# Two attention layers of a gated decoder: contexts and softmax denominators from one set of matmuls, output projected four steps later

## The chip, the cores and the metric

The kernel runs on one core of one Trainium2 chip. The metric is the device time of one execution in microseconds. The core has TensorE (PE, with its weight loads shown apart as PEld), VectorE (DVE), ScalarE (ACT), GpSimd (POOL), and SyncE (SP), which here only issues DMAs. Each engine works through its own list of instructions in the order in which it was written; an instruction that waits holds up all that stand behind it on its engine. Engines wait for each other by semaphores.

## The reference

Four layers work one after another on a state x of 32 batches of 128 tokens by 128 features. Each layer adds a gated cross attention to a context and a gated feed-forward part:

```python
x = x + tanh(g_xattn[0]) * L0_xattn(layernorm(x), ctx, ctx, key_mask, ...)
x = x + tanh(g_ffn[0]) * L0_ffn(layernorm(x), ...)
...
x = x + tanh(g_xattn[3]) * L3_xattn(layernorm(x), ctx, ctx, ...)
x = x + tanh(g_ffn[3]) * L3_ffn(layernorm(x), ...)
```

Only the attentions of layers 0 and 3 matter here. Both have 16 heads of 8 features:

```python
scores = einsum('bhqd,bhkd->bhqk', q, k) / sqrt(8)     # layer 0: masked keys get -1e9
attn = softmax(scores, axis=-1)
ctx = einsum('bhqk,bhkd->bhqd', attn, v)               # layer 3 sums this the same way
out = ctx @ Wo.T + bo
```

Queries, keys and values are linear in x and in the context. Layer 3 uses one small value matrix and one small output matrix for all heads.

## The kernel before

The program has eight stages, an attention and a feed-forward part for each layer. The attentions of layers 0, 2 and 3 come from one function, `attention_small`. Layer 2 calls it with `select=True` and takes its own branches; the change speaks of the branches for layers 0 and 3.

In these the loop runs over 32 batches, one per step b, software-pipelined by hand. Each engine has its own loop over b, and the order of the calls in it is the order of the work; no scheduler decides. Scores are made twice. `direct` makes them with queries on the partitions, for two halves of eight heads (pair 0 and 1), and VectorE takes the maximum of each (`maximum`). GpSimd splits the negated maxima into three bf16 parts (`split_max`), TensorE turns them (`turn_shift`), ScalarE copies them from PSUM (`copy_shift`). `crosswise` makes the scores again with keys on the partitions, into the one PSUM buffer `turned`; `shifts` adds the maxima to it there, and `exponents` takes the exponential on ScalarE and writes `probs` to SBUF. As `turned` holds eight heads, the second half can be made only when the exponential of the first has read it, and the other way round. In layer 0 `masks` adds the key mask by two more matmuls.

With `probs` of both halves, `contexts` makes the weighted values by 16 matmuls (16 heads, four at a time in four column groups of the array, padded to 32 columns each), and `sums` makes the softmax denominators by 16 more with a block of ones as the stationary operand, half a step later. Each f32 matmul shows as two instructions. Both results lie in the PSUM bank `heads[b % 2]`, which also holds the turned maxima. `normalise_heads` on VectorE takes the reciprocal of the denominators and multiplies; `project_out` multiplies by the output matrix into the same bank, and `add_result` adds it to x, two steps after the batch's own; `statistics` follows.

Beside that, every fourth step and its neighbours hold the fills for a group of four batches: TensorE makes keys, values, transposed inputs and queries, ScalarE copies and splits them, GpSimd does the rest of the splitting, and SP's queue replicates the parts over partitions (16 DMAs of 128 KB in a group). The fills of keys and of transposed inputs stand at the start of a step, those of queries and values between `shifts(b + 1, 0)` and `contexts(b)`. After the last group ten steps have no fills.

The order in a step of the loops, from the two engines of which the change speaks most:

```python
# PE                                   # ACT
direct(b + AHEAD, 0)                   exponents(b, 1)
crosswise(b, 1)                        copy_shift(b + 1)
masks(b + AHEAD, 0, b)                 exponents(b + 1, 0)
shifts(b, 1)
sums(b - 1)
turn_shift(b + 1)
direct(b + AHEAD, 1)
crosswise(b + 1, 0)
masks(b + AHEAD, 1, b + 1)
shifts(b + 1, 0)
contexts(b)
project_out(b - 1)
```

## Time and profile before

| | us |
|---|---|
| median of 3 runs | 1780.34 (1778.96 to 1781.08) |
| span of the profiled execution | 1775.3 |
| what lies around the span (median less span) | 5.0 |
| TensorE busy in the span | 1625.8 (92%) |
| VectorE | 1092.4 (62%) |
| ScalarE | 924.1 (52%) |
| GpSimd | 547.2 (31%) |

Attention of layer 0 runs from about 37 to 225 us of the span, that of layer 3 from about 1464 to 1649 us. The table's shares are averages over eight stages with different limits, so the two stages are read by their own rows. In a row of the timeline the first number is the start and the second the length in us; where several instructions are merged, x tells how many; a bracket at the end gives the idle time before it and what ended it.

### The profile page before, as it was taken

The numbers are of one execution on the slowest core, as the hardware profiler recorded it, in microseconds if no ns is written. First come the engines' busy times: TensorE is split into PE (matmuls) and PEld (weight loads), VectorE is DVE, ScalarE is ACT, GpSimd is POOL, SyncE is SP. The second block draws the span as 40 slices with busy tenths as digits, with TensorE's granted clock in tenths as the row PEclk, the third lists the DMA queues.
The fourth block names the chain that finished last, engine by engine and source line by source line (L and its number), as shares of the span: only waits on it lengthen the run. The fifth ranks groups of instructions, "written<-read, shape, count | busy, mean of one in ns | idle before, by whom it ended". The sixth has DMA issues, their size and how long they took to land. (4 is left out here: it accounts for less than half of the span.)

```text
span 1775.3 us, 50142 instructions
## 1 busy us (share of the span) xinstructions
PE 1625.8 (92%) x19432; PEld 1110.8 (63%) x19432; DVE 1092.4 (62%) x2384; ACT 924.1 (52%) x2277; POOL 547.2 (31%) x968
## 2 busy tenths in 40 slices
PE   3999989899999999987987799979999978999898
PEld 1666654577777777764775456646777755666454
DVE  4677767566666666645156788862223236778686
ACT  3666526455656565533444566534334346665354
POOL 3455309333333332310211345300000015543672
PEclk9999999999999999989999899979999999999999
DMA  7433040000000000010103434110000035330000
GB/s 180 124 103 97 4 122 1 10 7 5 7 8 5 8 8 5 2 48 0 48 0 81 115 104 116 31 37 1 1 0 0 0 79 150 100 91 18 7 19 25
DMA packets 103135, 78.25 MB, mean 44 GB/s; under 512 B 17168, under 2 KB 99856, under 8 KB 102928
## 3 DMA queue, kind: packets, MB, share of 16 engines
q1 hardware_dynamic: 96032, 73.03, 15.4%
q10 hardware_dynamic: 6896, 2.32, 0.7%
q8 instruction: 147, 2.41, 0.6%
q14 instruction: 60, 0.49, 0.1%
HBM read 22.88 MB, written 2.10 MB: 14 GB/s over the span
## 5 line engine op out<-in xcount | busy, mean ns | idle before, releaser
L990 DVE TENSOR_REDUCE neg_max<-scores 128x8 f32<-128x1024 f32 x192 | 233.8, 1219 | 72.5 <-PE scores L649 33.2
L2068 POOL TENSOR_TENSOR probs<-probs,inverse 128x512 f32<-128x512 f32 x128 | 133.3, 1041 | 315.2 <-DVE inverse L2273 315.0
L2207 ACT ACTIVATE probs<-scores,neg_max 128x128 f32<-128x128 f32 x512 | 180.7, 388 | 5.3 <-DVE neg_max L2265 5.3
L872 ACT ACTIVATE probs<-turned 128x1024 bf16<-128x1024 f32 (+1 forms) x128 | 131.1, 1024 | 85.8 <-PE turned L672 85.7
L1726 ACT ACTIVATE hidden_f<-hb_f,b_f 128x512 f32<-128x512 f32 x128 | 88.0, 687 | 128.8 <-PE hb_f L1672 128.5
L1681 PEld LDWEIGHTS yb_f<-w_f,hidden_f 128*128 128x128 f32 x1024 | 119.2, 192 | 14.8 <-issue 14.8
L2198 ACT ACTIVATE heads_t<-heads 128x512 f32<-128x512 f32 x64 | 38.2, 597 | 166.8 <-PE heads L2133 166.8
L489 POOL TENSOR_TENSOR k_all<-k_all,k_parts 128x512 f32<-128x512 f32 x24 | 27.8, 1158 | 312.9 <-ACT k_parts L798 312.9
L1681 PE MATMUL yb_f<-w_f,hidden_f 128*128 128x128 f32 x1024 | 119.3, 275 | 0.0
L2207 ACT ACTIVATION_READ_ACCUMULATOR probs<-scores,neg_max 128x1 f32 x512 | 116.9, 228 | 0.0
L1672 PE MATMUL hb_f<-xn_all_f,w_f 128*128 (+1 forms) x256 | 116.8, 600 | 0.0
L1751 DVE TENSOR_TENSOR y_sum_f<-yb_f,b_f 128x512 f32<-128x512 f32 x32 | 22.1, 692 | 150.5 <-PE yb_f L1681 150.5
L2265 DVE TENSOR_REDUCE neg_max<-scores 128x8 f32<-128x1024 f32 x64 | 78.2, 1222 | 35.0 <-PE scores L2117 35.0
L997 DVE RECIPROCAL inverse<-heads 128x128 f32<-128x128 f32 x96 | 91.0, 947 | 11.1 <-PE heads L712 8.7
L872 ACT ACTIVATE probs<-turned,key_cols 128x1024 f32<-128x1024 f32 x64 | 71.3, 1115 | 35.1 <-PE turned L672 35.1
L1871 PE MATMUL conv_f<-conv_weights_or_copies,xq_t_f 128*128 128x512 f32 x192 | 87.9, 593 | 0.3 <-ACT xq_t_f L1907 0.3
L2258 DVE COPY probs_t<-scores 128x512 f32<-128x512 f32 x128 | 81.8, 680 | 2.4 <-PE scores L2158 2.4
L2145 PEld LDWEIGHTS y_ps<-y_weights_or_value_parts,heads_t 128*128 128x128 f32 x512 | 68.3, 195 | 21.0 <-ACT heads_t L2198 19.1
L511 POOL CAST spread<-neg_max 128x16 bf16<-128x16 f32 x96 | 26.9, 280 | 175.6 <-issue 156.7
L672 PE MATMUL turned<-shift,ones_b 32*128 32x512 bf16 x384 | 75.6, 390 | 4.8 <-ACT shift L879 0.7
L1672 PEld LDWEIGHTS hb_f<-xn_all_f,w_f 128*128 128x128 f32 x256 | 46.9, 193 | 47.4 <-issue 47.4
L2117 PE MATMUL scores<-k_t,q_t 64*128 64x128 f32 x1024 | 74.4, 285 | 0.0
(340 smaller groups left out, 3820.9 us busy)
## 6 DMA issues: line engine op xcount, KB each, us to landing
k_rep<-k_parts SPq DMA_DIRECT2D x144, 128.0 KB, 2.5
q_rep<-q_parts SPq DMA_DIRECT2D x129, 128.0 KB, 2.5
ctx_t<-in_ctx_t_dram SPq DMA_DIRECT2D x24, 256.0 KB, 3.8
conv_weights_or_copies<-k_parts SPq DMA_DIRECT2D x32, 128.0 KB, 2.5
conv_weights_or_copies<-q_parts SPq DMA_DIRECT2D x32, 128.0 KB, 2.5
w_f<-in_L_ffn_W_dram SPq DMA_DIRECT2D x16, 256.0 KB, 3.2
x_state<-in_x_dram SPq DMA_DIRECT2D x4, 512.0 KB, 7.8
ctx_t<-in_ctx_t_dram SPq DMA_DIRECT2D x16, 128.0 KB, 2.1
```

What stands on the lines that cost most here:

```text
L672: last = nc.tensor.matmul(turned[:, (g % 2) * 512:(g % 2 + 1) * 512], ones_b[quad_rows(g), :], shift[quad_rows(g), b % 2, :], start=False, ...
L872: nc.scalar.activation(probs[:, b % 2, pair, :], turned[:, :], ACT.Exp, **bias).then_inc(s["exp_done"], 1)
L990: v.tensor_reduce(neg_max[:, b % 2, 8 * pair:8 * pair + 8], scores[pair][:, :].rearrange("p (h k) -> p h k", k=S), axis=X_AXIS, op=ALU.max ...
L997: v.reciprocal(inverse[:, :], heads[b % 2][:, S:2 * S]).then_inc(s["inv_done"], 1)
L1672: nc.tensor.matmul(hb[c][:, :], w1[:, e, c * P:(c + 1) * P], cols(xn_all, k, BT), start=True, stop=True).then_inc(h_done, 1)
L1681: last = nc.tensor.matmul(yb[e % 2][:, j * D:(j + 1) * D], hidden[:, e % 2, c, j * S:(j + 1) * S], w2[:, e, c, :], start=(c == 0), stop=(c ...
L1726: nc.scalar.activation(hidden[:, e % 2, c, :], hb[c][:, :], ACT.Gelu, bias=b1[:, e * HC + c:e * HC + c + 1]) \
L1871: nc.tensor.matmul(conv[b % 2][:, :], xq_t[:, b % 2, k:k + S], w_tap[:, k, :], start=(k == 0), stop=False)
L2068: nc.gpsimd.tensor_tensor(p4, p4, inverse[:, n % 2, CH * h:CH * h + CH].unsqueeze(2).to_broadcast([P, CH, S]), ALU.mult).then_inc(s["prob_ ...
L2207: last = nc.scalar.activation(probs[:, n % 2, h, c * S:(c + 1) * S], scores[n % 2][:, i * S:(i + 1) * S], ACT.Exp, bias=neg_max[:, n % 2, ...
L2258: v.tensor_copy(probs_t[:, n % 2, h, :], scores[n % 2][:, h * 512:h * 512 + 512]).then_inc(s["pt_done"], 1)
L2265: v.tensor_reduce(neg_max[:, n % 2, :], scores[n % 2][:, :].rearrange("p (h k) -> p h k", k=S), axis=X_AXIS, op=ALU.max, negate=True).then ...
```

## The change

For layers 0 and 3:

- The padded value tile gets ones between the values (of a head's 16 columns the even ones take a value, the odd ones a one), so that 16 matmuls give contexts and denominators in alternate rows. `contexts_and_sums(b, half)` replaces `contexts` and `sums`; eight of its matmuls stand behind `shifts(b, 1)`, ahead of `turn_shift`, and eight where `contexts` stood.
- ScalarE copies the result from PSUM to SBUF (`copy_heads(b - 1)`), between `exponents(b, 1)` and `copy_shift(b + 1)`.
- For each pair of batches four DMAs on SP's queue (`gather_heads`) sort the rows: values into one tile, denominators into another. The last pair uses SP and ACT, two DMAs each. The replicating DMAs of a group go in another order and stand behind a gather.
- VectorE takes the reciprocal of the sorted denominators (`normalise_heads(b - 3)`, now behind `maximum(b + 2, 1)`), GpSimd multiplies (`weigh_heads(b - 4)`).
- `project_out(b - 4)` stands behind `turn_shift`, writes into the other `heads` bank, and waits for `both_done` to reach b. `add_result` and `statistics` follow in the same step. The loops run up to four steps longer.
- Layer 0's output matrix is reordered on the host and loaded by one DMA in place of four. Setup writes the ones into the padded tile.

The diff, cut to its core:

```diff
-        for j in range(4):
-            load(eng, t["w_o"][32 * j:32 * j + 32, :],
-                 arg[pre + "Wo"].rearrange("(g j e) n -> j g e n", g=QUADS, j=4)[j])
+        if layer == 2:
...
+        else:
+            load(eng, t["w_o"][:, :], arg[pre + "Wo"])
...
+MOVED = 64
+DENSE = 2
+LATE = 4
...
+        def result_of(b):
+
+            return heads[b % 2 if select else (b + 1) % 2][:, 0:D]
...
+        def gather_heads(eng, i, halves):
+
+            eng.wait_ge(s["both_done"], 2 * i + 2)
+            wait(eng, s["heads_ready"], 2 * (i - DENSE + 1))
+            for half in halves:
+                rows = slice(64 * half, 64 * half + 64)
+                for odd in range(2):
+                    eng.dma_start(dense[rows, i % DENSE, odd, :, :], both[odd:P:2, i % DENSE, :, half * S:half * S + S]) \
+                        .then_inc(moved[i % DENSE], 16)
...
+            def weigh_heads(b):
+                if not real(b):
+                    return
+                pool.wait_ge(s["inv_done"], b + 1)
+                wait(pool, s["y_done"], b - 1)
+                p.tensor_tensor(heads_t[:, b % 2, :], dense[:, b // 2 % DENSE, 0, b % 2, :], inverse[:, b % 2, :], ALU.mult) \
+                    .then_inc(s["heads_ready"], 1)
...
+            def contexts_and_sums(b, half):
...
+                pe.wait_ge(s["exp_done"], 2 * b + half + 1)
+                if half == 0:
+                    pe.wait_ge(s["vpad_ready"], b + 1)
+                    wait(pe, s["both_done"], b - 1)
+                    wait(pe, s["x_done"], b - LATE)
+                for u in (2 * half, 2 * half + 1):
+                    first = APART * u - 2 * DK * (u % 2)
+                    for j in range(4):
+                        last = nc.tensor.matmul(heads[b % 2][32 * j:32 * j + 32, half * S:half * S + S],
+                                                v_pad[:, b % 2, first + 32 * j:first + 32 * j + 32],
+                                                probs[:, b % 2, half, (u % 2 * 4 + j) * S:(u % 2 * 4 + j + 1) * S],
+                                                start=(u % 2 == 0), stop=(u % 2 == 1), skip_group_check=True)
+                if half == 1:
+                    last.then_inc(s["sums_done"], 1)
...
                 pe.wait_ge(s["heads_ready"], b + 1)
-                nc.tensor.matmul(heads[b % 2][:, 0:D], heads_t[:, b % 2, :], w_o[:, :], start=True, stop=True) \
+                if not select:
+                    pe.wait_ge(s["both_done"], min(b + LATE, NB))
+                nc.tensor.matmul(result_of(b), heads_t[:, b % 2, :], w_o[:, :], start=True, stop=True) \
...
+                contexts_and_sums(b, 0)
                 turn_shift(b + 1)
+                if not select:
+                    project_out(b - LATE)
...
                 contexts(b)
-                project_out(b - 1)
+                contexts_and_sums(b, 1)
...
+            def copy_heads(b):
...
+                act.wait_ge(s["sums_done"], b + 1)
+                i = b // 2
+                if i >= DENSE and b % 2 == 0:
+                    act.wait_ge(moved[i % DENSE], MOVED * (i // DENSE))
+                nc.scalar.activation(both[:, i % DENSE, b % 2, :], heads[b % 2][:, 0:2 * S], ACT.Copy).then_inc(s["both_done"], 1)
...
                 exponents(b, 1)
+                copy_heads(b - 1)
                 copy_shift(b + 1)
...
-                add_result(b - 2)
                 maximum(b + AHEAD, 0)
-                statistics(b - 2)
+                if not select:
+                    add_result(b - LATE)
+                statistics(b - (2 if select else LATE))
...
                 maximum(b + AHEAD, 1)
+                if not select:
+                    normalise_heads(b - LATE + 1)
```

How the order moves is shown at three places. First TensorE in one steady step of layer 0, from the turned maxima on; `scores1` is written by `direct`, `turned` by `crosswise` and `shifts`. Before:

```order
L682 MATMUL heads0_0<-identb,spread 128x128 [waits x_done_0,spread_ready_0]
L682 MATMUL heads0_0<-identb,spread 128x128 x3
L610 MATMUL scores1_0<-k_rep1_0,q_rep1_0 128x128 [waits max1_done_0,k_ready_0,xnt_done_0]
L610 MATMUL scores1_0<-k_rep1_0,q_rep1_0 128x128 x7
L610 MATMUL turned_0<-q_rep0_0,k_rep0_0 128x128 [waits exp_done_0]
L610 MATMUL turned_0<-q_rep0_0,k_rep0_0 128x128 x7
L649 MATMUL scores1_0<-key_rows_0,own_row_0 128x512 x2
L672 MATMUL turned_0<-shift_0,ones_b 128x512 [waits shift_ready_0]
L672 MATMUL turned_0<-shift_0,ones_b 128x512
L700 MATMUL heads0_0<-probs_0,v_pad 32x128 [waits shift_ready_0,x_done_0,vpad_ready_0,exp_done_0]
L700 MATMUL heads0_0<-probs_0,v_pad 32x128 x15
L726 MATMUL heads1_0<-w_o_0,heads_t_0 128x128 [waits heads_ready_0]
```

The same stretch of a step now, from the first half of the joined matmuls on (L804 is the projection):

```order
L760 MATMUL heads0_0<-probs_0,v_pad 32x128 [waits both_done_0,x_done_0,vpad_ready_0,exp_done_0]
L760 MATMUL heads0_0<-probs_0,v_pad 32x128 x7
L744 MATMUL heads0_0<-identb,spread 128x128 [waits x_done_0,spread_ready_0]
L744 MATMUL heads0_0<-identb,spread 128x128 x3
L804 MATMUL heads1_0<-w_o_0,heads_t_0 128x128 [waits both_done_0,heads_ready_0]
L672 MATMUL scores1_0<-conv_weights_or_copies 128x128 [waits max1_done_0,k_ready_0,xnt_done_0]
L672 MATMUL scores1_0<-conv_weights_or_copies 128x128 x7
L672 MATMUL turned_0<-q_rep1_0,k_rep1_0 128x128 [waits exp_done_0]
L672 MATMUL turned_0<-q_rep1_0,k_rep1_0 128x128 x7
L711 MATMUL scores1_0<-key_rows_0,own_row_0 128x512 x2
L734 MATMUL turned_0<-shift_0,ones_b 128x512 [waits shift_ready_0]
L734 MATMUL turned_0<-shift_0,ones_b 128x512
```

The projection has moved from behind the contexts to a place ahead of `direct` and `crosswise`, and has a second semaphore to wait for.

ScalarE around the copy of the turned maxima, in a step without fills. Before:

```order
L872 ACTIVATE probs_0<-turned_0,key_cols_0 128x1024 [waits sums_done_0,st_done_0]
L879 ACTIVATE shift_0<-heads0_0 128x512 [waits st_done_0,shift_turned_0]
L872 ACTIVATE probs_0<-turned_0,key_cols_0 128x1024 [waits sums_done_0,st_done_0]
L802 ACTIVATE q_parts_0<-q_all_0 128x512 [waits q_rest_0]
L872 ACTIVATE probs_0<-turned_0,key_cols_0 128x1024 [waits sums_done_0,st_done_0]
```

The same place now (L955 the exponential, L971 the new copy, L962 that of the maxima):

```order
L955 ACTIVATE probs_0<-turned_0,key_cols_0 128x1024 [waits sums_done_0,st_done_0]
L971 ACTIVATE both_0<-heads1_0 128x256 [waits sums_done_0]
L962 ACTIVATE shift_0<-heads0_0 128x512 [waits st_done_0,shift_turned_0]
L955 ACTIVATE probs_0<-turned_0,key_cols_0 128x1024 [waits sums_done_0,st_done_0]
L885 ACTIVATE q_parts_0<-q_all_0 128x512 [waits q_rest_0]
L955 ACTIVATE probs_0<-turned_0,key_cols_0 128x1024 [waits sums_done_0,st_done_0]
```

The copy stands behind the exponential of the second half; its completion raises `both_done`.

VectorE at the end of layer 0, after its last maximum. Before, two batches were left:

```order
L1016 BN_STATS ln_stats<-x_state 128x6 [waits x_done_0]
L997 RECIPROCAL inverse_0<-heads0_0 128x128 [waits sums_done_0]
L1000 TENSOR_TENSOR heads_t_0<-heads0_0,inverse_0 128x128 [waits y_done_0,inv_done_0]
L1009 SCALAR_TENSOR_TENSOR x_state<-heads0_0,tanh_g,x_state 128x128 [waits bias_added_0,y_done_0]
L1016 BN_STATS ln_stats<-x_state 128x6 [waits x_done_0]
L997 RECIPROCAL inverse_0<-heads1_0 128x128 [waits sums_done_0]
L1000 TENSOR_TENSOR heads_t_0<-heads1_0,inverse_0 128x128 [waits y_done_0,inv_done_0]
L1009 SCALAR_TENSOR_TENSOR x_state<-heads1_0,tanh_g,x_state 128x128 [waits bias_added_0,y_done_0]
L1016 BN_STATS ln_stats<-x_state 128x6 [waits x_done_0]
```

Now the last four batches' rows read:

```order
L1094 RECIPROCAL inverse_0<-dense_0 128x128 [waits heads_ready_0,moved0_0]
L1109 SCALAR_TENSOR_TENSOR x_state<-heads1_0,tanh_g,x_state 128x128 [waits bias_added_0,y_done_0]
L1116 BN_STATS ln_stats<-x_state 128x6 [waits x_done_0]
L1094 RECIPROCAL inverse_0<-dense_0 128x128 [waits heads_ready_0,moved0_0]
L1109 SCALAR_TENSOR_TENSOR x_state<-heads0_0,tanh_g,x_state 128x128 [waits bias_added_0,y_done_0]
L1116 BN_STATS ln_stats<-x_state 128x6 [waits x_done_0]
L1094 RECIPROCAL inverse_0<-dense_0 128x128 [waits heads_ready_0,moved1_0]
L1109 SCALAR_TENSOR_TENSOR x_state<-heads1_0,tanh_g,x_state 128x128 [waits bias_added_0,y_done_0]
L1116 BN_STATS ln_stats<-x_state 128x6 [waits x_done_0]
L1094 RECIPROCAL inverse_0<-dense_0 128x128 [waits heads_ready_0,moved1_0]
L1109 SCALAR_TENSOR_TENSOR x_state<-heads0_0,tanh_g,x_state 128x128 [waits bias_added_0,y_done_0]
L1116 BN_STATS ln_stats<-x_state 128x6 [waits x_done_0]
```

Each reciprocal but the first now stands behind the addition and the statistics of an earlier batch, and the multiplication has left VectorE's list.

## Rows read from the trace of the kernel before

**Rows 1.** Busy by window, layer 0: PE, PEld, DVE, ACT, POOL; clock, DMA.

```profile
176.00:210.00 34.00, 34.00 (x798) 23.92 (x798) 28.76 (x44) 19.81 (x22) 12.59 (x37) 1.00 0.05 13
```

**Rows 2.** Timeline of TensorE, layer 0, one step without fills.

```profile
200.37 1.08 PE L712 MATMUL heads<-probs,ones_pad 128*32 128x128 f32 x32
201.39 0.40 PE L682 MATMUL heads<-identb,spread 128*128 128x128 bf16 x4
201.72 0.40 PE L610 MATMUL scores<-k_rep,q_rep 64*128 64x128 bf16 x8
201.95 0.39 PE L610 MATMUL turned<-q_rep,k_rep 64*128 64x128 bf16 x8
202.27 0.39 PE L649 MATMUL scores<-key_rows,own_row 32*128 32x512 bf16 x2
202.47 0.39 PE L672 MATMUL turned<-shift,ones_b 32*128 32x512 bf16 x2
...
204.78 0.39 PE L672 MATMUL turned<-shift,ones_b 32*128 32x512 bf16 x2
```

**Rows 3.** Timeline of ScalarE, the exponentials of that step.

```profile
200.52 1.11 ACT L872 ACTIVATE probs<-turned,key_cols 128x1024 f32<-128x1024 f32 x1 [1.23 <-PE turned L672]
...
202.90 1.11 ACT L872 ACTIVATE probs<-turned,key_cols 128x1024 f32<-128x1024 f32 x1 [0.49 <-PE turned L672]
205.25 1.11 ACT L872 ACTIVATE probs<-turned,key_cols 128x1024 f32<-128x1024 f32 x1 [1.23 <-PE turned L672]
```

**Rows 4.** Timeline of ScalarE, layer 3: three exponentials in a row, and the last.

```profile
1543.69 1.02 ACT L872 ACTIVATE probs<-turned 128x1024 f32<-128x1024 f32 x1 [0.44 <-PE turned L672]
...
1546.11 1.02 ACT L872 ACTIVATE probs<-turned 128x1024 f32<-128x1024 f32 x1 [0.48 <-PE turned L672]
...
1548.41 1.02 ACT L872 ACTIVATE probs<-turned 128x1024 f32<-128x1024 f32 x1 [0.23 <-PE turned L672]
...
1642.55 1.02 ACT L872 ACTIVATE probs<-turned 128x1024 f32<-128x1024 f32 x1 [1.05 <-PE turned L672]
```

**Rows 5.** Timeline of all engines, layer 3's start: work behind an exponential.

```profile
1475.11 1.00 ACT L872 ACTIVATE probs<-turned 128x1024 f32<-128x1024 f32 x1
...
1476.01 0.59 ACT L879 ACTIVATE shift<-heads 128x512 bf16<-128x512 bf16 x1
1476.16 0.40 PE L610 MATMUL turned<-q_rep,k_rep 64*128 64x128 bf16 x8 [0.49 <-ACT probs L872]
```

**Rows 6.** Timeline of TensorE, layer 3's end: a projection that was waited for.

```profile
1644.92 0.49 PE L726 MATMUL heads<-w_o,heads_t 128*128 128x128 f32 x2 [0.22 <-DVE heads_t L1000]
1645.34 1.08 PE L712 MATMUL heads<-probs,ones_pad 128*32 128x128 f32 x32
```

**Rows 7.** Timeline of ScalarE, next stage: a copy from PSUM of 256 columns.

```profile
232.27 0.38 ACT L1076 ACTIVATE xn_t_all_f<-bank_f 128x256 f32 x1 [0.85 <-PE bank_f L1069]
```

**Rows 8.** Timeline of all engines, layer 3: the turn of the inputs, a fill.

```profile
1559.50 0.66 PE L548 MATMUL scores<-ident,xn 128*128 128x128 f32 x4 [0.61 <-DVE neg_max L990]
```

**Rows 9.** Timeline of VectorE, layer 3's end.

```profile
1643.59 0.96 DVE L997 RECIPROCAL inverse<-heads 128x128 f32<-128x128 f32 x1 [1.01 <-PE heads L712]
...
1645.45 0.35 DVE L1009 SCALAR_TENSOR_TENSOR x_state<-heads,tanh_g,x_state 128x128 f32<-128x128 f32 x1 [0.58 <-PE heads L726]
1645.83 0.29 DVE L1016 BATCH_NORM_STATS2 ln_stats<-x_state 128x6 f32<-128x128 f32 x1
...
1648.74 0.29 DVE L1016 BATCH_NORM_STATS2 ln_stats<-x_state 128x6 f32<-128x128 f32 x1
```

**Rows 10.** Timeline of GpSimd, layer 3's end: two inputs of 128 columns.

```profile
1639.20 0.46 POOL L500 TENSOR_TENSOR v_pad<-v_all,b_v 128x128 f32<-128x128 f32 x1 [0.84 <-PE heads L712]
```

**Rows 11.** Timeline of SP's queue, setup: the loads of the output matrix.

```profile
11.71 2.87 SPq L107 DMA_DIRECT2D w_o<-in_L_xattn_Wo_dram  x4
```

**Rows 12.** DMA issues: count, size each, us from issue to landing.

```profile
out_dram<-x_state SPq DMA_DIRECT2D x2, 64.0 KB, 1.5
```

**Rows 13.** Timeline of TensorE, layer 0's start, at half the clock.

```profile
45.08 0.64 PE L610 MATMUL turned<-q_rep,k_rep 64*128 64x128 bf16 x8
```

More of the change, by code:

```diff
@@ L357, in attention_small @@
             dropped = sb("dropped", [P, 4, S], BF16)
-            v_parts, ones_half = st.v_parts, sb("ones_half", [P, 32 + 3 * DK], BF16)
+            v_parts = st.v_parts
+        else:
+            both, dense = sb("both", [P, DENSE, 2, 2 * S]), sb("dense", [P, DENSE, 2, 2, S])
         scores = [ps("scores0", 8 * S), ps("scores1", 8 * S)]
@@ L379, in attention_small @@
                  "shift_ready st_done exp_done sums_done inv_done heads_ready y_done x_done bq_ready mask_ready chain "
-                 "high_done rest_done mid_done").split()
+                 "high_done rest_done mid_done both_done").split()
         s = {n: sem(n) for n in names}
+        moved = [sem(f"moved{i}") for i in range(DENSE)]
         s_done, max_done = (s["s0_done"], s["s1_done"]), (s["max0_done"], s["max1_done"])
@@ L463, in _ @@
                     replicate_queries(0, 0)
-            for c in range(1, NG):
-                wait(sp, s["st_done"], 8 * (c - 2))
-                for part in range(3):
-                    replicate_keys(c, part)
-                for part in range(3):
-                    replicate_queries(c, part)
-                if c + CR - 1 < NG:
-                    load_context(c + CR - 1)
+            if select:
+                for c in range(1, NG):
+                    wait(sp, s["st_done"], 8 * (c - 2))
+                    for part in range(3):
+                        replicate_keys(c, part)
+                    for part in range(3):
+                        replicate_queries(c, part)
+                    if c + CR - 1 < NG:
+                        load_context(c + CR - 1)
+                return
+            for part in range(3):
+                replicate_keys(1, part)
+            for part in range(3):
+                replicate_queries(1, part)
+            load_context(CR)
+            for b in range(0, NB + 2, 2):
+                if b >= 2:
+                    gather_heads(sp, b // 2 - 1, (0,) if b == NB else (0, 1))
+                c = b // GB + 2
+                if c < NG and b % GB == 0:
+                    sp.wait_ge(s["st_done"], 8 * (c - 2))
+                    replicate_keys(c, 0)
+                    replicate_keys(c, 1)
+                    replicate_queries(c, 0)
+                    replicate_keys(c, 2)
+                    replicate_queries(c, 1)
+                    replicate_queries(c, 2)
+                    if c + CR - 1 < NG:
+                        load_context(c + CR - 1)
         @block.gpsimd
@@ L679, in turn_shift @@
                 pe.wait_ge(s["spread_ready"], b + 1)
-                wait(pe, s["x_done"], b - 2)
+                wait(pe, s["x_done"], b - 2 if select else b - LATE - 1)
                 for j in range(4):
@@ L706, in sums @@
             def sums(b):
-                if not real(b):
+                if not real(b) or not select:
                     return
@@ L711, in sums @@
                     for j in range(4):
[L712 to L720 removed]
+                        nc.tensor.matmul(heads[b % 2][32 * j:32 * j + 32, S:2 * S], ones_pad[:, (3 - g) * DK:(3 - g) * DK + 32],
+                                         probs[:, b % 2, g // 2, ((g % 2) * 4 + j) * S:((g % 2) * 4 + j + 1) * S],
+                                         start=(g == 0), stop=False, skip_group_check=True)
+                topk["dropped_ready"](pe, b)
+                nc.tensor.matmul(heads[b % 2][:, S:2 * S], own_rows[:, b % 8, :], dropped[:, b // 8, :],
+                                 start=False, stop=True, skip_group_check=True).then_inc(s["sums_done"], 1)
             def project_out(b):
@@ L879, in copy_shift @@
                 nc.scalar.activation(shift[:, b % 2, :], shift_ps[b % 2], ACT.Copy).then_inc(s["shift_ready"], 1)
-            for b in range(-AHEAD, NB):
+            def copy_heads(b):
+                if not real(b) or select:
+                    return
+                act.wait_ge(s["sums_done"], b + 1)
[3 more added lines that the diff above has]
+                nc.scalar.activation(both[:, i % DENSE, b % 2, :], heads[b % 2][:, 0:2 * S], ACT.Copy).then_inc(s["both_done"], 1)
+                if b == NB - 1:
+                    gather_heads(act, i, (1,))
+            for b in range(-AHEAD, NB + 1):
                 for kind, c in first_fills(b):
@@ L1016, in statistics @@
                 v.bn_stats(cols(st.stats, b, 6), cols(st.x, b, D))
-            for b in range(-AHEAD, NB + 2):
+            for b in range(-AHEAD, NB + (2 if select else LATE)):
                 if select:
                     choose_start(b)
-                add_result(b - 2)
+                    add_result(b - 2)
                 maximum(b + AHEAD, 0)
-                statistics(b - 2)
+                if not select:
+                    add_result(b - LATE)
+                statistics(b - (2 if select else LATE))
                 if not select and (b + 10) % 4 == 0 and TQ0 <= (b + 10) // 4 < NG:
```

68 lines of the change are left out of this document (39 added, 29 removed).

## The prediction

> **What bounds the kernel now.** I read the busy shares by window first: in layer 0's steps without fills TensorE is busy for all of 34.00 us at a granted clock of 1.00, VectorE for 28.8, ScalarE for 19.8 [rows 1]. A reader would stop there: fewer matmuls, less time. So I read the timeline of the two engines that hand work to each other. TensorE's step holds 32 instructions of `sums` in 1.08 us, then direct scores, cross scores, mask and shift, each as soon as the one before it leaves [rows 2]. ScalarE's exponential takes 1.11 and has waited 0.49 or 1.23 us for the shift [rows 3]. I call the start of the exponential of a batch's second half E1, that of the next batch's first half E0. E1 to E0 is 202.90 - 200.52 = 2.38, E0 to E1 is 205.25 - 202.90 = 2.35, a step 4.73. There is one buffer `turned`, so an exponential must end before the next cross scores start, and these must be shifted before the next exponential. That loop is the floor: exponential 1.11, handover, cross to shift 0.32 + 0.20 (201.95, 202.27, 202.47), shift to exponential 0.43. Layer 3 stands nearer to it: 2.42 and 2.30, a step 4.72, with an exponential of 1.02 [rows 4].
>
> **What the joined matmuls save.** 32 instructions in place of 64. The 32 of `sums` start at 200.37 and the next group, the turn, at 201.39 [rows 2], so 1.02 us of a TensorE step go. Where TensorE waited on nothing, that would be a step of 3.7. The loop above decides what of it reaches the end.
>
> **The wait that is added.** `project_out(b - 4)` writes into the bank from which ScalarE copies batch b - 1, and waits for that copy. On ScalarE the copy is written behind the exponential of E1. On TensorE the projection stands ahead of `direct` and `crosswise`, so what is queued behind the waiting instruction is the very work that the next exponential needs. Its price in layer 0, from E1:
> - exponential to the start of the next ScalarE instruction: 1.11 less an overlap of 0.10 (1475.11 + 1.00 against 1476.01 [rows 5]) = 1.01
> - the copy of 128x256: 0.38 [rows 7], handover to TensorE 0.05 (1476.11 to 1476.16 [rows 5])
> - projection to the next matmul 0.42 (1644.92 to 1645.34, a projection that also had waited [rows 6])
> - direct to cross 0.23, cross to mask 0.32, mask to shift 0.20, shift to E0 0.43 [rows 2, 3]
>
> Sum 3.04, against 2.38 before: +0.66. From E0 to E1 nothing new is waited for, and TensorE has 0.5 less to do: 1.11 + 0.05 + 0.32 cross to shift (mask and shift start together there) + 0.47 (204.78 to 205.25) = 1.95, against 2.35: -0.40. Step 4.99, +0.26. In layer 3 there is no mask and the exponential is 0.09 shorter: 0.92 + 0.38 + 0.05 + 0.42 + 0.23 + 0.32 + 0.43 = 2.75 (+0.33), and 1.02 + 0.05 + 0.32 + 0.43 = 1.82 (-0.48). Step 4.57, -0.15. Not seen in a trace: the copy in this very place. Its lower bound is that it has ended before TensorE arrives (the first rival); its upper, the 0.59 of a copy of twice the columns [rows 5], +0.21 a step. I take the row of its own size.
>
> **Steps with fills.** The same +0.66 or +0.33 falls on the E1 side. On the other side the key and value step loses half the contexts (0.51) and the projection (0.2 of its 0.42, as the rest lies beside an exponential): -0.05 in layer 0, -0.37 in layer 3. In the query step the direct scores wait for ScalarE's copy of the queries, which the contexts used to cover, so its E0 side gains between 0 and 0.92; I take 0.55: +0.1 and -0.2. The turn of the inputs waits 0.61 us for VectorE's maximum already [rows 8], and that maximum's scores now stand behind the projection: between nothing and the full +0.66 or +0.34; I take +0.3. With the plain step a group of four is +0.6 in layer 0 and -0.4 in layer 3. Four such groups run with projections: +2.4 and -1.7. About eleven other steps with projections go by the plain step, a little less where fills lie near: 11 x 0.26 less 0.4 = +2.5, and 11 x -0.15 less 0.4 = -2.0. The first four steps of each layer have no projection and so no wait; there the saved matmuls count. E1 to E0 is then bound by the loop, 2.28 to 2.38, and about 0.6 a step is gained (0.45 to 1.0): -2.5 in each layer.
>
> **Setup.** Four loads of the output matrix stand 2.87 us in SP's queue [rows 11]; one is left, so up to 2.2 us of issue go ahead of layer 0. VectorE's own setup is close behind, so I take -1.8, bounds 0 and -2.2. The ones are written once and lie beside the loads.
>
> **GpSimd, VectorE, DMAs.** VectorE loses the multiplication and trades a reciprocal from PSUM for one from SBUF; GpSimd gains one product of 0.46 a step [rows 10] and has room, as it has only 12.6 busy in 34 us [rows 1]. I cost both at nothing; their cover is two steps of slack. A gather is four DMAs at 0.72 of queue each (2.87 / 4 [rows 11]) and 1.5 to landing [rows 12]: 4.4 us, out of some 7 from the second copy of a pair to the reciprocal that waits. It is hidden unless replicating DMAs stand ahead of it (third rival).
>
> **The end of a layer.** Before, the last exponential starts at 1642.55 and the last statistics end at 1648.74 + 0.29 [rows 4, 9]: 6.5 us. Now four batches are unfinished there, and on VectorE each reciprocal but the first stands behind the addition and statistics of an earlier batch. So their ends are serial: reciprocal, product on GpSimd, projection, addition, statistics. Such a round took 2.24 before (1643.59 to 1645.83 [rows 9]); with GpSimd's 0.46 for VectorE's shorter product and two handovers, +0.24, and 0.2 for the wait of the next reciprocal behind the statistics, 2.7. The first starts some 2.55 behind the last exponential; four rounds 10.8: the end 13.4 behind it, +6.9 in each layer. Bounds: if the reciprocals ran ahead a round would be the 1.4 from product to statistics, +1.7; with late gathers +9. I take the middle figure, because the order on VectorE is written.
>
> **Sum.** Layer 0: 2.4 + 2.5 - 2.5 - 1.8 + 6.9 = +7.5. Layer 3: -1.7 - 2.0 - 2.5 + 6.9 = +0.7. Together +8.2 on the profiled span of 1775.3, with the 5.0 by which the median of the runs exceeds that span: 1788.5.
>
> **Rivals.**
> *The copy does not bind (faster).* If ScalarE reaches the copy and ends it while TensorE is still at the first half of the joined matmuls and the turn, only the loop of VectorE's maxima is left: maximum, split, turn, copy, and projection and addition between: about 4.3 a step. Then 28 steps of a layer gain 0.43 each, 24 us in two layers; with -5.0 for the first steps, -1.8 and +13.8 the sum is -17: 1763. It decides where TensorE arrives later than 1.44 behind E1. Against it: TensorE has 0.51 of matmuls and 0.33 of turn to do there, and stands at the projection at about 0.9. Chance 0.12.
> *The projection costs less than its row.* Waiting, its weights may be in place already; then 0.2 for the 0.42, -0.2 in the some 44 steps whose projection nothing else covers, -9: 1780. For it: weight loads run beside matmuls in this trace. Against: the projection of [rows 6] had waited too. Chance 0.14.
> *Gathers land late (slower).* If four of a group's sixteen replicating DMAs stand ahead of a gather in SP's queue, 4 x 0.72 use up the 2.6 of slack, and the reciprocal, with the maxima behind it on VectorE, waits. At 2 us for three pairs of each layer, 12 in all: 1801. Chance 0.10.
> *The clock falls.* TensorE now stalls some 0.6 in each step where it stalled nowhere [rows 1]. At half the clock cross to mask took 0.64 where it takes 0.39 as one record [rows 13, 2], 1.64 times; TensorE's part of a step's chain, 2.4 us, would grow by 1.5, in 52 to 56 steps with projections about 80: 1868. Against it: layer 3 has waits of TensorE of 0.6 in its fill steps [rows 8] and its exponentials keep their pace [rows 4]. Chance 0.04.
> The Trainium skill, "TensorE: Matmul & The Clock Gate", section "A second HAM failure mode: psum-queue depth-cycling", describes a kernel in which TensorE idled briefly but often between groups of matmuls, and its clock oscillated between the two levels. By that rule the time would be that of the last rival; the trace of before, at 1.00 without stalls [rows 1], neither bears it out nor excludes it.
>
> **How the numbers follow.** My forecast has 0.60, with its own range of 1783 to 1794 from the bounds of the projection-free steps, the fills and the drain. Runs of this kernel differ by about 0.1%, so I call 0.2%, 3.6 us, no change: 1776.8 to 1783.9. Faster: the first rival, 0.12, and 0.05 of the second's lower side, in all 0.17. Same: the rest of the second, 0.09, and 0.07 of the forecast's low end, 0.16. Slower: the rest of the forecast, 0.53, and the last two, 0.14, together 0.67. For eight times in ten the range is 1774 to 1802; the first rival and the clock lie outside it.
>
> **What the profile after would show.** TensorE's projection has idle time ahead of it, ended by ScalarE's copy into `both`; exponentials in layer 0 lie 3.04 and 1.95 apart, in layer 3 2.75 and 1.82; 13.4 us follow the last exponential of each layer; layer 0's first exponential comes 1.8 earlier; the granted clock stays at 1.00 in the steady steps. Projections without idle time ahead of them, or ended by the product, show the first rival or the third; a reciprocal that waits for a DMA in mid-layer shows the third. Steps under 4.6 in layer 0 make the forecast wrong, as would a drain under 9 us.

## The result: slower by 1%, twice what was forecast

The changed kernel took 1797.3 us (median of 4 runs, 1794.4 to 1799.7) beside 1779.65 for the kernel before (1776.8 to 1781.1): a ratio of 1.0107 with a 95% interval of 1.0083 to 1.0132. Run again later beside other kernels it took 1791.2 against 1778.2, 1.0086 (1.0067 to 1.0104). The forecast was 1788.5, so +8.2 where +17.7 and +13.0 were measured. The profiled execution has a span of 1798.0, 22.7 above the one before; it is one of the two longer of the four runs (1799.7), so its 22.7 is more than the 17.7 between the medians. Both spans can be cut at the first and last exponential of each layer and at the last statistics:

| stretch, us | before | after | difference | forecast |
|---|---|---|---|---|
| start to layer 0's first exponential | 46.29 | 44.58 | -1.71 | -1.8 |
| layer 0, first to last exponential | 172.64 | 177.17 | +4.53 | +2.4 |
| its end, to the last statistics | 6.48 | 14.63 | +8.15 | +6.9 |
| from there to layer 3's first exponential | 1246.27 | 1246.43 | +0.16 | 0 |
| layer 3, first to last exponential | 170.87 | 174.57 | +3.70 | -6.2 |
| its end | 6.48 | 14.73 | +8.25 | +6.9 |
| rest | 126.27 | 125.89 | -0.38 | 0 |

**The step.** TensorE and ScalarE of the changed kernel in one step of layer 0 without fills (start, length, and in brackets the idle time ahead and what ended it):

```profile
179.01 1.11 ACT L955 ACTIVATE probs<-turned,key_cols 128x1024 f32<-128x1024 f32 x1 [0.86 <-PE turned L734]
...
180.03 0.37 ACT L971 ACTIVATE both<-heads 128x256 f32<-128x256 f32 x1
...
180.54 0.46 PE L804 MATMUL heads<-w_o,heads_t 128*128 128x128 f32 x2 [0.52 <-ACT both L971]
180.94 0.40 PE L672 MATMUL scores<-k_rep,q_rep 64*128 64x128 bf16 x8
...
181.17 0.39 PE L672 MATMUL turned<-q_rep,k_rep 64*128 64x128 bf16 x8
...
181.49 0.39 PE L734 MATMUL turned<-shift,ones_b 32*128 32x512 bf16 x2
...
181.96 1.11 ACT L955 ACTIVATE probs<-turned,key_cols 128x1024 f32<-128x1024 f32 x1 [1.08 <-PE turned L734]
```

Read down: exponential, copy, projection (which waited 0.52 for the copy), direct, cross, shift, exponential. This is the chain that the forecast wrote down; it takes 2.95 where [rows 3] had 2.38. The other side takes 1.97, a step 4.92.

**A late gather.** The same view some us later, with VectorE, GpSimd and SP's queue:

```profile
175.44 4.45 SPq L489 DMA_DIRECT2D q_rep<-q_parts  x5
...
180.31 1.95 SPq L471 DMA_DIRECT2D dense<-both  x3
...
186.12 0.95 DVE L1094 RECIPROCAL inverse<-dense 128x128 f32<-128x128 f32 x1 [2.97 <-DMA dense<-both]
...
187.65 0.79 PE L804 MATMUL heads<-w_o,heads_t 128*128 128x128 f32 x2 [2.70 <-POOL heads_t L582]
...
188.78 0.64 PE L672 MATMUL turned<-q_rep,k_rep 64*128 64x128 bf16 x8
...
190.04 1.11 ACT L955 ACTIVATE probs<-turned,key_cols 128x1024 f32<-128x1024 f32 x1 [4.24 <-PE turned L734]
```

The gather stood in SP's queue behind five replicating DMAs, the reciprocal waited 2.97 for it and TensorE 2.70 for the product. The view ends at the third of the gather's four DMAs; the fourth was issued at 182.30 and landed 3.79 later, where the median in this profile is 2.15, so some 1.6 of the lateness is slow landing and the rest the place in the queue. Behind TensorE's wait the cross scores take 0.64, the length of [rows 13]. This step's E1 to E0 is 6.11.

**Half clock.** The windows of the changed kernel (busy time of PE, PEld, DVE, ACT, POOL; then the granted clock, DMA share, GB/s):

```profile
150.00:182.00 32.00, 25.22 (x475) 15.78 (x478) 22.42 (x33) 21.34 (x32) 16.62 (x38) 1.00 0.46 127
184.00:194.00 10.00, 6.71 (x98) 3.98 (x90) 5.98 (x7) 4.35 (x7) 3.07 (x10) 0.66 0.10 27
...
222.00:238.00 16.00, 5.56 (x40) 3.19 (x31) 7.06 (x17) 2.06 (x4) 2.14 (x12) 0.55 0.08 25
...
1524.00:1528.00 4.00, 3.88 (x42) 2.41 (x42) 2.07 (x2) 1.90 (x4) 3.67 (x8) 0.58 0.61 174
1548.00:1558.00 10.00, 9.78 (x90) 5.45 (x92) 4.87 (x7) 4.85 (x8) 5.71 (x14) 0.50 0.31 90
```

In the ordinary steps TensorE is now busy for 25.2 of 32 us and the clock is 1.00 all the same. It falls in four kinds of place: in and behind the wait for the late gather, in both ends, in some fill steps of layer 3, and (not shown) at the start of both layers, where layer 0's first step (to 46.0) and layer 3's first two (1476 to 1493) ran at 0.50. Before, it was 1.00 from the second exponential of either layer to the last. Where a fall in layer 3 begins, VectorE first, then TensorE:

```profile
1521.16 0.35 DVE L1109 SCALAR_TENSOR_TENSOR x_state<-heads,tanh_g,x_state 128x128 f32<-128x128 f32 x1 [1.26 <-PE heads L804]
...
1521.75 1.09 DVE L1007 TENSOR_SCALAR xn<-x_state,ln_mean,ln_rstd 128x128 f32<-128x128 f32 x4
...
1522.77 1.21 DVE L1085 TENSOR_REDUCE neg_max<-scores 128x8 f32<-128x1024 f32 x1
...
1524.04 1.11 PE L609 MATMUL scores<-ident,xn 128*128 128x128 f32 x4 [1.47 <-DVE neg_max L1085]
...
1525.48 0.64 PE L672 MATMUL turned<-q_rep,k_rep 64*128 64x128 bf16 x8
```

The turn of the inputs waited 1.47 for VectorE, 0.61 before [rows 8], and runs at half clock: 1.11 for 0.66. The maximum for which it waited (1522.77) stands on VectorE's list behind the addition, which had itself waited 1.26 for the projection, and behind the statistics and the normalisation of the inputs; before the change the addition stood ahead of both maxima of a step.

**The end.** One round of the end of layer 0:

```profile
229.80 0.35 DVE L1109 SCALAR_TENSOR_TENSOR x_state<-heads,tanh_g,x_state 128x128 f32<-128x128 f32 x1 [1.42 <-PE heads L804]
230.19 0.29 DVE L1116 BATCH_NORM_STATS2 ln_stats<-x_state 128x6 f32<-128x128 f32 x1
230.40 0.94 DVE L1094 RECIPROCAL inverse<-dense 128x128 f32<-128x128 f32 x1
231.41 0.45 POOL L582 TENSOR_TENSOR heads_t<-dense,inverse 128x128 f32<-128x128 f32 x1 [2.50 <-DVE inverse L1094]
231.92 0.80 PE L804 MATMUL heads<-w_o,heads_t 128*128 128x128 f32 x2 [2.16 <-POOL heads_t L582]
232.75 0.35 DVE L1109 SCALAR_TENSOR_TENSOR x_state<-heads,tanh_g,x_state 128x128 f32<-128x128 f32 x1 [1.42 <-PE heads L804]
```

Addition to addition is 2.95, four times; each instruction stands behind the one above it.

### The profile page after: what moved, and what is told of

The parts are those of the page before. It is cut to its first block and busy times, and to the rows that moved or that the text cites. A ratio compares the mean times of both kernels' runs of the same rounds, so it can differ in the third digit from the quotient of the medians.

```text
span 1798.0 us, 46407 instructions
## 1 busy us (share of the span) xinstructions
PE 1592.4 (89%) x17384; PEld 1063.0 (59%) x17384; DVE 1076.3 (60%) x2320; ACT 932.3 (52%) x2341; POOL 569.0 (32%) x1033
## 3 DMA queue, kind: packets, MB, share of 16 engines
q8 instruction: 131, 2.15, 0.5%
## 5 line engine op out<-in xcount | busy, mean ns | idle before, releaser
L955 ACT ACTIVATE probs<-turned 128x1024 bf16<-128x1024 f32 (+1 forms) x128 | 130.9, 1022 | 100.4 <-PE turned L734 100.4
L804 PE MATMUL heads<-w_o,heads_t 128*128 128x128 f32 x192 | 49.1, 340 | 54.2 <-ACT both L971 31.5
L955 ACT ACTIVATE probs<-turned,key_cols 128x1024 f32<-128x1024 f32 x64 | 71.2, 1113 | 49.2 <-PE turned L734 49.2
L760 PE MATMUL heads<-probs,v_pad 128*32 128x128 f32 x2048 | 86.7, 290 | 0.0
L1109 DVE SCALAR_TENSOR_TENSOR x_state<-heads,tanh_g,x_state 128x128 f32<-128x128 f32 x96 | 33.5, 349 | 75.1 <-PE heads L804 75.1
```

The source lines that it names most:

```text
L760: last = nc.tensor.matmul(heads[b % 2][32 * j:32 * j + 32, half * S:half * S + S], v_pad[:, b % 2, first + 32 * j:first + 32 * j + 32], pr ...
L955: nc.scalar.activation(probs[:, b % 2, pair, :], turned[:, :], ACT.Exp, **bias).then_inc(s["exp_done"], 1)
```

## Experiments

Each is the changed kernel with the edit shown. Ratios are against the kernel before on the same chip.

**1. Copy ahead of the exponential.**

```diff
+                copy_heads(b - 1)
                 exponents(b, 1)
-                copy_heads(b - 1)
                 copy_shift(b + 1)
```

> ScalarE copies the heads of batch b-1 ahead of the exponential of the second half instead of behind it; nothing else changes. Theory (the added wait lies on the chain, and TensorE's idling in it lets the clock fall for some us): the projection waits no more, from E1 to E0 in layer 0 the order half of the joined matmuls 0.51, turn 0.33, projection 0.42, direct 0.23, cross to E0 0.95 remains, 2.44 for 2.95; in layer 3 2.24 for 2.82; some 0.5 in 52 steps, and granted clock 1.00 in the steady steps: 1765 to 1772. Rival (the copy only moves the limit to VectorE's maxima, steps of 4.5 to 4.6, and the clock falls as before, since it falls because fewer matmuls are left): 1780 to 1788.

Measured: 1760.3 (1759.5 to 1764.4), ratio 0.9901 (0.9887 to 0.9916), below the expected range. One moved line turns 1% slower into 1% faster. Its step:

```profile
189.97 0.37 ACT L971 ACTIVATE both<-heads 128x256 f32<-128x256 f32 x1
...
190.93 1.11 ACT L955 ACTIVATE probs<-turned,key_cols 128x1024 f32<-128x1024 f32 x1 [0.58 <-PE turned L734]
...
191.93 0.49 PE L804 MATMUL heads<-w_o,heads_t 128*128 128x128 f32 x2
192.35 0.40 PE L672 MATMUL scores<-k_rep,q_rep 64*128 64x128 bf16 x8
192.58 0.39 PE L672 MATMUL turned<-q_rep,k_rep 64*128 64x128 bf16 x8
...
193.37 1.11 ACT L955 ACTIVATE probs<-turned,key_cols 128x1024 f32<-128x1024 f32 x1 [0.79 <-PE turned L734]
```

The copy runs in ScalarE's idle time, the projection has no bracket, E1 to E0 is 2.44 as expected, and 2.08 in most steps with fills, which was better than expected. The half-clock part of the expectation fell: a late gather in each layer and a half-clock fill in layer 3 are still there. So the copy's wait costs time by itself, and the falls that are left do not need it. The turn of the inputs in layer 3 still waits 1.48 for VectorE.

**2. TensorE's wait filled.** The first half of the joined matmuls is made twice.

```diff
                 contexts_and_sums(b, 0)
+                if b >= LATE:
+                    contexts_and_sums(b, 0)
                 turn_shift(b + 1)
```

> The first half of the joined matmuls is made twice from step 4 on, 16 instructions more in each step, 0.53 us of TensorE, ahead of the turn; the result is the same. Theory (TensorE waits 0.55 in each step for the copy anyway, and its idling lets the clock fall): the steps keep 4.92 and 4.66, the projection's wait shrinks from 0.55 to nearly nothing, and the stretches at 0.50 inside the two loops go: 4 to 8 us less than the changed kernel, 1789 to 1793, with more work. Rival (the clock falls for another reason, such as a late gather or the wait for VectorE in the fills): the stretches stay, and 0 to 0.1 a step comes on top: 1797 to 1803.

Measured: 1792.6 (1787.1 to 1797.0), 1.0082 (1.0062 to 1.0101). The steps kept 2.95 and 1.97 with 16 instructions more in each, which shows that TensorE's busy time is not the limit of these steps. The time lies in the theory's range, but the profile still has a half-clock fill in layer 3, half clock behind a late gather there and in the first step of both layers: on the clock the run is inconclusive.

**3. Reciprocals ahead in the end.**

```diff
                 maximum(b + AHEAD, 0)
+                if not select and b >= NB - AHEAD:
+                    normalise_heads(b - LATE + 1)
                 if not select:
                     add_result(b - LATE)
...
-                if not select:
+                if not select and b < NB - AHEAD:
                     normalise_heads(b - LATE + 1)
```

> In the last steps, where VectorE has no maxima left, the reciprocal of a batch stands ahead of the addition of the one before it. Theory (the drain of 14.7 us is four rounds in series because of VectorE's order): a round is 2.95 less the reciprocal's 0.94 and one handover, about 1.9; the gather of the last pair then ends last at about 8 us behind the last exponential, and the drain takes 11.5 to 12.5: 2 to 3 us less in each layer, 1791 to 1793. Rival (the gathers bind, the order hides nothing): under 1 us in each layer, 1796 to 1798.

Measured: 1787.1 (1783.3 to 1790.0), 1.0054 (1.0039 to 1.0069). The ends take 11.24 and 10.78 for 14.63 and 14.73, 3.4 and 4.0 less, a little more than expected. VectorE's timeline there:

```profile
227.33 0.95 DVE L1094 RECIPROCAL inverse<-dense 128x128 f32<-128x128 f32 x1 [1.45 <-DMA dense<-both]
...
229.70 0.35 DVE L1109 SCALAR_TENSOR_TENSOR x_state<-heads,tanh_g,x_state 128x128 f32<-128x128 f32 x1
...
231.05 0.35 DVE L1109 SCALAR_TENSOR_TENSOR x_state<-heads,tanh_g,x_state 128x128 f32<-128x128 f32 x1 [0.67 <-PE heads L804]
```

The last two additions are 1.35 apart, not 2.95; now the last gather is waited for.

**4. Gather ahead of the last five replicating DMAs.**

```diff
+            def early(b):
+                return b % GB == 2 and (b - 2) // GB + 2 < NG
+
             for b in range(0, NB + 2, 2):
-                if b >= 2:
+                if b >= 2 and not early(b):
                     gather_heads(sp, b // 2 - 1, (0,) if b == NB else (0, 1))
...
                     replicate_keys(c, 2)
+                    if early(b + 2):
+                        gather_heads(sp, b // 2, (0, 1))
                     replicate_queries(c, 1)
```

> On SP's queue the gather of the pair that stood behind all sixteen replicating DMAs of a group now stands ahead of the last five. Theory (layer 0 lost 3.2 us once, where that gather landed late for VectorE's reciprocal, and 0.6 more at half the clock that followed): no reciprocal waits for a DMA in mid-layer, the E1 to E0 of 6.11 becomes 2.95: 3 to 4 us less than the changed kernel, 1793 to 1794.5. Rival (the clock falls there on its own and the late gather only coincides): the stretch at 0.50 stays near 188 us: under 1.5 us less.

Measured: 1791.7 (1790.6 to 1797.8), 1.0085 (1.0070 to 1.0101). No reciprocal in mid-layer waits for a DMA, the 6.11 is 2.95, and the clock there is whole (first row), while fills of layer 3 still run at half clock:

```profile
184.00:194.00 10.00, 7.92 (x158) 4.80 (x160) 7.84 (x12) 6.03 (x9) 3.58 (x12) 1.00 0.18 51
1515.00:1519.00 4.00, 3.91 (x43) 2.38 (x43) 2.03 (x2) 1.97 (x4) 3.71 (x8) 0.57 0.63 169
...
1563.00:1571.00 8.00, 7.76 (x64) 4.41 (x64) 4.89 (x7) 3.52 (x5) 4.86 (x11) 0.50 0.33 92
```

The median, though, is about the 1791.2 of the changed kernel's second measurement; this profile spends half clock in layer 0's first step and in three fills of layer 3. The wait is shown, its price in the total is not.

**5. Edits 1, 3 and 4 together.**

> Three edits together: the copy of the heads ahead of the exponential, the reciprocals ahead of the additions in the last steps, the gather ahead of the last five replicating DMAs. Theory (three separate losses): the gains add up. From the first of them alone, 1760.3, go some 6 us of drain (13.2 to about 10 in each layer) and some 8.7 of late gathers (6.02 to 2.44 and 6.03 to 2.27, with the half clock behind them): 1744 to 1748. Rival (they hide each other: a gather that comes in time only shows the next wait): 1752 to 1757.

Measured: 1741.3 (1738.2 to 1747.8), 0.9806 (0.9785 to 0.9827). The gains add up: 19 below run 1, where 12 to 16 were expected. The ends take 9.75 and 9.80.

**6. Edits 2 and 4.**

> The changed kernel with the first half of the joined matmuls made twice and the gather moved ahead. Theory (the clock falls in the loops where TensorE idles much, in the fills of layer 3 and behind a late gather, whichever wait it is): with the idle time filled and no late gather the granted clock is 1.00 through both loops once they run, every step of layer 3 has its clean lengths (2.82, 1.84, 3.59, 3.58), and the 5 us that the run with the gather alone lost at half clock in layer 3 are back: 1785 to 1788. Rival (the fall has nothing to do with idle time): stretches at 0.50 stay in layer 3, 1791 to 1795.

Measured: 1792.2 (1785.7 to 1795.3), 1.0080 (1.0061 to 1.0099). This is the rival's range. Two half-clock fills stay in layer 3. The copy's wait is filled there (0.1 to 0.2 left of 0.6) and the turn's wait is still 1.5, so these falls do not need the copy's wait.

**7. Projection last.** Edits 1 and 4, the projection moved, the addition one step later.

```diff
                 turn_shift(b + 1)
-                if not select:
-                    project_out(b - LATE)
...
                 contexts_and_sums(b, 1)
-                if select:
-                    project_out(b - 1)
+                project_out(b - (1 if select else LATE))
...
-            for b in range(-AHEAD, NB + (2 if select else LATE)):
+            for b in range(-AHEAD, NB + (2 if select else LATE + 1)):
...
+                if not select:
+                    add_result(b - LATE - 1)
                 maximum(b + AHEAD, 0)
-                if not select:
-                    add_result(b - LATE)
-                statistics(b - (2 if select else LATE))
+                statistics(b - (2 if select else LATE + 1))
```

> The copy ahead of the exponential and the gather ahead, as in the joint version, but the projection at the end of TensorE's step and the addition at the start of VectorE's next one, in place of the reordered drain. Theory (what is left of the change's price on the chain is the projection's 0.42 ahead of direct and cross): E1 to E0 falls from 2.44 to about 2.1 in the steps without fills, some 12 in a layer, 0.35 each: 1737 to 1742. Rival (VectorE decides: two maxima of 1.22, reciprocal 0.94, addition and statistics 0.64, and the addition now waits for the projection ahead of a maximum): steps of 4.4 as before, 1745 to 1750.

Measured: 1735.9 (1733.3 to 1740.3), 0.9772 (0.9754 to 0.9789), the fastest of all. Layer 3's plain steps have E1 to E0 of 2.00 and 1.87 on the other side; layer 0 keeps 2.31. The turn of the inputs waits only 0.14 in layer 3, and no step of layer 3 falls to half clock:

```profile
1525.32 0.49 PE L809 MATMUL heads<-w_o,heads_t 128*128 128x128 f32 x2
1525.95 0.66 PE L614 MATMUL scores<-ident,xn 128*128 128x128 f32 x4
```

**8. The joint version with the turn's wait filled** by three f32 matmuls into a place that is overwritten:

```diff
+                if not select and b > LATE and any(kind == "t" for kind, c in todo):
+                    wait(pe, s["x_done"], b - LATE)
+                    for _ in range(3):
+                        nc.tensor.matmul(heads[b % 2][:, 0:D], st.ident[:, :], w_o[:, :], start=True, stop=True)
```

> The joint version of three edits, with three f32 matmuls of 128x128 more, to a place that is overwritten later, ahead of each turn of the inputs, where TensorE waits 1.4 us for VectorE. Theory (idling there lets the clock fall): no stretch at 0.50 inside the loops, the fill steps that took 4.2 to 4.7 take 3.1 or 3.6, 1 to 4 us less than the joint version. Rival: the stretches stay, and the added matmuls cost 0 to 2 us.

Measured: 1741.8 (1740.9 to 1747.4), 0.9804 (0.9787 to 0.9822), no gain over 5. No fill fell to half clock (one did in 5), but layer 3's first steps ran at half clock in this profile and took 3.1 us longer than in 5.

**9. Edit 4 and the same filling, on the changed kernel.**

> The changed kernel with the gather ahead, and with three f32 matmuls more ahead of each turn of the inputs, to a place that is overwritten later. In five of the six profiles so far in which that turn waits 1.4 us or more for VectorE one to three such steps of layer 3 ran at half clock; in the two where it waits 0.6 (the kernel before, and the joint version so filled) and the one where it waits for nothing none did. Theory (that idle time, and not the 0.55 for the copy, lets the clock fall in layer 3): no stretch at 0.50 inside either loop, the fill steps take 3.58 and 2.82 throughout, 3 to 5 us less than the run with the gather alone: 1787 to 1789. Rival (chance, or the copy's wait): one to three such stretches stay: 1791 to 1794.

Measured: 1788.8 (1786.5 to 1792.3), 1.0069 (1.0051 to 1.0086). TensorE ahead of the turn, and layer 3 as a whole:

```profile
1515.59 0.94 PE L817 MATMUL heads<-w_o,ident 128*128 128x128 f32 x6
1517.14 0.66 PE L614 MATMUL scores<-ident,xn 128*128 128x128 f32 x4 [0.61 <-DVE neg_max L1094]
```

```profile
1490.00:1640.00 150.00, 127.76 (x2172) 78.12 (x2170) 107.97 (x154) 101.37 (x152) 79.20 (x189) 1.00 0.39 106
```

In this window the copy's wait is untouched (0.6 in 26 steps), TensorE idles 22 of 150 us, and the clock is 1.00 throughout. Outside it "no stretch at 0.50 inside either loop" did not come true: layer 3's first steps ran at 0.50, and in layer 0 the clock fell at 213.5 and made the last two steps 0.80 longer than in run 11, although no single wait of TensorE in the 8 us before was over 0.67.

All nine profiles in which the turn waits 1.4 or more have one to three half-clock fills in layer 3; the four in which it waits 0.6 or less (before, 7, 8, 9) have none. The expectation's five of six is a miscount; it was seven of seven by then. Turn by turn, 18 of the 36 waits of 1.5 in layer 3 were followed by half clock. Runs 8 and 9 fill the wait with matmuls, run 7 takes it away without adding any, so the wait is what the falls in these fills need. It is not all that they need, as half of the waits had no fall. The gain in time is not clear of the noise: 2.4 less than the changed kernel on the same chip (run 11), with intervals that overlap.

**10. Four loads again.**

```diff
-            load(eng, t["w_o"][:, :], arg[pre + "Wo"])
+            for j in range(4):
+                load(eng, t["w_o"][32 * j:32 * j + 32, :], arg[pre + "Wo"][32 * j:32 * j + 32, :])
```

> The changed kernel with its output matrix of layers 0 and 3 loaded by four DMAs again. Theory (the single load lets layer 0 start earlier): the first exponential starts 1 to 2 us later than the 43.0 to 44.6 of the kernels with one load, at 45 to 46.3. Rival (the loads lie beside other work of the setup, and run to run scatter made the difference): 43.0 to 44.6 again.

Measured, one run: 1792.0; the first exponential at 43.94, among the 43.0 to 44.6 of the rest. The rival is right as far as one run tells: the single load brings nothing that shows.

**11. The changed kernel again.**

> The changed kernel once more, beside the others. Both theories: 1794 to 1800, one late gather or two, one to three steps at half clock in layer 3.

Measured: 1791.2 (1789.6 to 1797.3), below the expected band at its lower end. Its profile (span 1788.2) has the first exponential of layer 0 at 43.28, late gathers in both layers (E1 to E0 of 4.39 and 4.08), three half-clock fills, but whole clock in layer 3's first steps, which took 3.3 us more in the first profile.

## Why the prediction was right in sign and wrong in size

**The wait in the chain: right.** "The work that the next exponential needs" does queue behind the copy. By its terms: exponential to copy 1.02 (1.01 forecast), copy to projection 0.51 (0.43), projection 0.40 (0.42, and not the 0.2 of the second rival), direct to cross 0.23, cross to shift 0.32 (0.52: mask and shift started together here, so the sum came to 2.95 and not 3.04), shift to exponential 0.47 (0.43). Layer 3 has 2.82 and 1.84 (2.75 and 1.82). Undone by edit 1 it is worth 31 to 37 us, 1791.2 or 1797.3 to 1760.3.

**Both loops without half clock and late gathers: off by about 2 in each, in opposite directions.** Layer 0 takes 173.49 in run 9, of which 0.80 is half clock in its last two steps: 172.7, +0.05 against the +2.4 forecast; a group of four cost 0.15 and not 0.6. Layer 3 of the first profile less its losses (below) is 174.57 - 4.7 - 3.3 = 166.6, -4.3 against -6.2: a plain step gained 0.06 and not 0.15, a group of four 0.07 and not 0.4. That the two errors nearly cancel in the sum is luck.

**"It is hidden unless replicating DMAs stand ahead of it (third rival)": the first of the two steps that failed.** The sum held nothing for late gathers. The gather of one pair in layer 0 had the last five replicating DMAs ahead of it and landed 2.97 late; 6.11 - 2.95 = 3.16 and 0.56 of half clock behind it make 3.7 of the +4.53 (another 0.76 is half clock in the layer's first step, 3.55 for the 2.79 of run 11). The mechanism stood in the third rival, priced for three pairs in each layer; in each profile of the changed kernel it struck once in each layer, for 4.0 in the first and 3.2 in run 11, so it should have been a term of the sum at that size.

**The clock: the second step that failed, as a rival of all or nothing.** It was given 80 us at 0.04, and left out of the sum otherwise. That "the granted clock stays at 1.00 in the steady steps" is right, although TensorE waits 0.52 for the copy in each. In layer 3 it fell in or just behind the turn's wait, which was worth 1.09 (4.67 for 3.58) at 1524 and 1.09 + 0.93 + 1.32 at 1548 to 1558, with 0.3 of a late gather 4.7; and 3.3 in its first two steps. The forecast had the place in hand: for the turn it took "+0.3" and priced that at full clock. Measured, the wait grew by 0.86, and not for the reason given ("that maximum's scores now stand behind the projection"): in run 1, where the projection waits for nothing, the turn still waits 1.48. The maximum itself stands behind the addition on VectorE; run 7, which moves projection and addition, leaves 0.14. The Trainium skill, "TensorE: Matmul & The Clock Gate", section "HAM oscillation — how this bites in real kernels", tells of a kernel that waited for DMA between bursts of matmuls and started each burst at the lower of its two levels. The row at 1524.04 and runs 7 to 9 show the like behind a wait for VectorE, but with a wait of 1.47 only half of the fills in layer 3 and none in layer 0 fell. The section that the prediction named, on short idling between groups, was not borne out in the steady steps: the clock is 1.00 at 0.52 a step. The fall in run 9 at 213.5, with no wait over 0.67, leaves open what short idling does in the last steps of a layer.

**The end: right, a little short.** Rounds took 2.95 for 2.7, with the projection at half clock (0.80 for 0.46); +8.2 for +6.9 in each layer, 2.6 in all. Run 3 shows that VectorE's order made them serial.

**Setup: right number, wrong reason.** -1.71 came, but run 10 keeps it with four loads, so the number was right by luck. What else moved the start by 1.7 to 3.3 is open; the kernel before has one profile only.

Sum for the first profile: of the 14.5 between +22.7 and +8.2, 4.0 are late gathers with the half clock behind one of them, 7.7 other half clock in layer 3, 0.8 in layer 0's first step, 2.6 the ends; the rest, -0.6, is the two loops' own errors and the small rows of the table. **Open:** when a layer starts at half clock, which changed between runs of the same kernel (3.3 us in layer 3), why only some of the turn's waits were followed by half clock, and what moving the gather is worth in the median, which runs 4 and 11 do not tell apart.

## What to carry to other kernels

Before an instruction is given a new semaphore, write down what is queued behind it on its own engine and what stands ahead of the releaser on the other: here a copy that could run in ScalarE's idle time was put behind a 1.1 us exponential, and moving that one line was worth 31 to 37 us. When work is taken off an engine, look for single waits that grow, as the turn's did from 0.6 to 1.5, and count a clock that falls there as a term of the sum. Order in a DMA queue is part of a DMA's latency; here the gather that came late stood behind the last group's replicating DMAs, where the steps without fills (4.92) follow those with fills (5.9 on average).

## What the runs showed of the hardware

In run 9 the clock stayed at 1.00 with TensorE idle for 22 of 150 us in pieces of up to 0.6. It fell to 0.50 for 3.4 to 10.2 us in or behind 18 of 36 single waits of 1.5 us in the fills of layer 3, and behind TensorE's waits of 1.9 to 3.0 us for late gathers. It never fell in the fills of layer 0, where the turn waited as long (1.4 to 1.5, 36 times) and the mask adds four matmuls to a step; why not there is open. In the last steps of a layer it also fell without such a wait (run 9 at 213.5). A DMA of a gather, 64 KB with rows from every second partition, took 2.1 us from issue to landing (median; up to 3.8 in the first profile), against 1.5 for a store of the same size to DRAM [rows 12].
